# Rows of h of blocks 1 to 3: transposed by VectorE from quarters loaded back from memory, instead of by TensorE

### What is the reference?

```python
x = x + (0.6 * sigmoid(si[:, :, None] + sj[:, None, :] + b) + 0.4 * layernorm(x))   # si, sj from ctx_512
h = layernorm(x)
combine = top4_normalised(softmax(h @ gate_w.T))                                      # (rows, 16)
shared = (silu(h @ g.T) * (h @ u.T)) @ shared_down.T * sigmoid(h @ gate_vec.T)
for e in range(16):
    acc += (silu(h @ g_e.T) * (h @ u_e.T)) @ down_e.T * combine[:, e]
out = x + shared + acc
```

### What does the change do?

For blocks 1 to 3 the stores of h move one iteration forward, and four DMA per tile load the stored rows back, into the same ring, so that a partition holds a quarter of each of four rows. VectorE transposes the tile in 32x32 squares with one instruction into a ring of two tiles in SBUF; ScalarE and VectorE make the high and low parts from there, and not from a PSUM bank. TensorE keeps the transposes of block 0, which now read every fourth column; those of blocks 1 to 3 go, with their wait for the logits of the block before; the router takes a wait for the logits over. The order of the contraction changes (row 4q + m in place of 128m + q), and the host orders the weights of the gate, the up product and the router to match.

```diff
         coef = sb("coef", [P, 2, TILES], F32)
+        ht_rows = sb("ht_rows", [P, 2, H], F32)
         SMALL, FIRST, SECOND = 22528, 4 * BUF_W, 4 * RING * SH_BUF
...
             if t < TILES - GROUP:
                 return acc_first[:, t * H:(t + 1) * H]
             return acc_last[:, (t - TILES + GROUP) * H:(t - TILES + GROUP + 1) * H]
+        def turned_rows(t):
+            return ps_sy[t][:, :] if t < GROUP else ht_rows[:, t % 2, :]
         def wsh_part(s, part, lo):
...
                 sp.wait_ge(h_ready, t + 1)
                 sp.dma_start(h_dram[t * P:(t + 1) * P, :], hn_ring[:, t % GROUP, :]).then_inc(hn_out[t % GROUP], 16)
+            def load_quarters(t):
+                q = t % GROUP
+                sp.wait_ge(hn_out[q], (t // GROUP + 1) * 16)
+                for i in range(KC):
+                    src = h_dram[t * P:(t + 1) * P, i * P:(i + 1) * P].rearrange("(s r) f -> r s f", s=KC)
+                    sp.dma_start(hn_ring[i * P // KC:(i + 1) * P // KC, q, :].rearrange("r (s f) -> r s f", s=KC),
+                                 src).then_inc(quarters_in[q], 16)
             def store_out(t):
...
                 if s + RING + 1 < SLOTS:
                     load_chunk(s + RING + 1)
                 for g, base in BASE.items():
+                    if s == base + 6:
+                        for t in range(g * GROUP, (g + 1) * GROUP):
+                            store_h(t)
                     if s == base + 7:
                         for t in range(g * GROUP, (g + 1) * GROUP):
-                            store_h(t)
+                            load_quarters(t)
                 if s % SCH == 0 and s > 0:
                     for t in range(s // SCH * GROUP - GROUP, s // SCH * GROUP):
                         store_out(t)
...
                 act.wait_ge(chains_done, t // GROUP + 1)
                 if t >= GROUP:
-                    act.wait_ge(ht_done, t - GROUP + 1)
+                    act.wait_ge(ht_done, GROUP)
+                    at_least(act, turned, t - 2 * GROUP + 1)
                     act.wait_ge(hn_out[t % GROUP], t // GROUP * 16)
                 nc.scalar.activation(hn_ring[:, t % GROUP, :], rows_of(t), ACT.Identity,
                                      bias=mr[:, t:t + 1], scale=rstd[:, 1, t + GROUP:t + GROUP + 1]).then_inc(h_ready, 1)
...
             def shared_ht_hi(t):
-                act.wait_ge(ht_done, t + 1)
-                bank_of = ps_sy[t] if t < GROUP else ps_tr
+                if t < GROUP:
+                    act.wait_ge(ht_done, t + 1)
+                else:
+                    act.wait_ge(turned, t - GROUP + 1)
                 b, j = t // GROUP, t % GROUP
                 at_least(act, up_done, (b - HT_SLOTS + 1) * SCH)
                 nc.scalar.activation(sht[:, b % HT_SLOTS, 0, :, j * P:(j + 1) * P],
-                                     bank_of[:, :].rearrange("p (k t) -> p k t", k=KC), ACT.Copy).then_inc(hthi_done, 1)
+                                     turned_rows(t).rearrange("p (k t) -> p k t", k=KC), ACT.Copy).then_inc(hthi_done, 1)
             def shared_silu(s):
...
                     if s == base + 6:
                         h_rows(t + 2)
                         h_rows(t + 3)
-                    if s == base + 7:
+                    if s == base + 8:
                         shared_ht_hi(t)
-                    if s == base + 8:
-                        shared_ht_hi(t + 2)
+                        shared_ht_hi(t + 1)
                 for b, first in ROUTER_AT.items():
                     if s == first + 2:
                         gate_of(b)
                 shared_at_hi(s)
                 for g, base in BASE.items():
                     t = g * GROUP
-                    if s == base + 7:
-                        shared_ht_hi(t + 1)
                     if s == base + 8:
+                        shared_ht_hi(t + 2)
                         shared_ht_hi(t + 3)
...
             def shared_ht_lo(t):
-                bank_of = ps_sy[t] if t < GROUP else ps_tr
                 b, j = t // GROUP, t % GROUP
                 dve.wait_ge(hthi_done, t + 1)
                 v.tensor_tensor(sht[:, b % HT_SLOTS, 1, :, j * P:(j + 1) * P],
-                                bank_of[:, :].rearrange("p (k t) -> p k t", k=KC),
+                                turned_rows(t).rearrange("p (k t) -> p k t", k=KC),
                                 sht[:, b % HT_SLOTS, 0, :, j * P:(j + 1) * P], ALU.subtract).then_inc(htlo_done, 1)
+            def turn(t):
+                dve.wait_ge(quarters_in[t % GROUP], t // GROUP * KC * 16)
+                at_least(dve, htlo_done, t - 1)
+                v.transpose(ht_rows[:, t % 2, :].rearrange("p (m s r) -> p s m r", m=KC, s=KC),
+                            hn_ring[:, t % GROUP, :].rearrange("p (s f m) -> p s m f", s=KC, m=KC)).then_inc(turned, 1)
             def shared_product(s):
...
                     v.memset(act_buf[:, :], 0.0)
                 for g, base in BASE.items():
                     t = g * GROUP
-                    if s == base + 7:
-                        shared_ht_lo(t)
                     if s == base + 8:
+                        turn(t)
+                        turn(t + 1)
+                    if s == base + 9:
                         shared_ht_lo(t + 2)
+                        shared_ht_lo(t + 3)
                 shared_product(s)
                 shared_at_lo(s)
                 for g, base in BASE.items():
                     t = g * GROUP
-                    if s == base + 7:
+                    if s == base + 8:
+                        shared_ht_lo(t)
+                        turn(t + 2)
                         shared_ht_lo(t + 1)
-                    if s == base + 8:
-                        shared_ht_lo(t + 3)
+                        turn(t + 3)
                 if s % SCH == 0 and s > 0:
                     for t in range(s // SCH * GROUP - GROUP, s // SCH * GROUP):
                         keep_out(t)
...
             def transpose_rows(t):
                 pe.wait_ge(h_ready, t + 1)
-                bank_of = ps_sy[t] if t < GROUP else ps_tr
-                if t >= GROUP:
-                    pe.wait_ge(htlo_done, t)
+                rows = hn_ring[:, t, :].rearrange("p (q m) -> p m q", m=KC)
                 for k in range(KC):
-                    ins = pe.transpose(bank_of[:, k * P:(k + 1) * P], hn_ring[:, t % GROUP, k * P:(k + 1) * P], ident[:, :])
+                    ins = pe.transpose(ps_sy[t][:, k * P:(k + 1) * P], rows[:, k, :], ident[:, :])
                 ins.then_inc(ht_done, 1)
             def router(b):
                 pe.wait_ge(htlo_done, (b + 1) * GROUP)
+                at_least(pe, logits_kept, b)
                 pe.wait_ge(rwlo_done, 1)
                 for k in range(KC):
                     pe.matmul(ps_tr[:, :], rw_both[:, k, :], sht[:, b % HT_SLOTS, 0, k, :], start=k == 0, stop=False)
...
                 pe.wait_ge(shlo_done, PARTS * s + 1)
                 at_least(pe, prod_done, s - 1)
                 gate_or_up(s, 0, gate_done)
-                for g, base in BASE.items():
-                    if s == base + 7:
-                        pe.wait_ge(logits_kept, g)
-                        transpose_rows(g * GROUP)
-                    if s == base + 8:
-                        transpose_rows(g * GROUP + 2)
                 pe.wait_ge(shlo_done, PARTS * s + 2)
                 at_least(pe, silu_done, s)
                 gate_or_up(s, 1, up_done)
-                for g, base in BASE.items():
-                    if s == base + 7:
-                        transpose_rows(g * GROUP + 1)
-                    if s == base + 8:
-                        transpose_rows(g * GROUP + 3)
                 for g, first in ROUTER_AT.items():
                     if s == first:
                         router(g)
...
     a = lambda v: np.asarray(v)
-    gate_up = a(L0_ffn_shared_gate_up).reshape(2, SCH, P, KC, P).transpose(1, 4, 0, 3, 2).reshape(SCH, P, 2 * H)
+    gate_up = a(L0_ffn_shared_gate_up).reshape(2, SCH, P, P, KC).transpose(1, 3, 0, 4, 2).reshape(SCH, P, 2 * H)
     down = a(L0_ffn_shared_down).T.reshape(SCH, P, H)
     experts = a(L0_ffn_expert_gate_up)
     experts = np.concatenate([experts[:, I:], experts[:, :I]], axis=1)
...
         "in_ctx_t": a(ctx_512).reshape(TOKENS, D_CTX).T,
         "in_w_ij": a(L0_xattn_W).reshape(2, D_CTX).T,
         "in_bias": np.broadcast_to(a(L0_xattn_b).reshape(1, 1), (P, 1)),
-        "in_gate_t": router.reshape(LOGITS, KC, P).transpose(2, 1, 0),
+        "in_gate_t": router.reshape(LOGITS, P, KC).transpose(1, 2, 0),
         "in_sh": np.concatenate([gate_up, down], axis=2).reshape(SI, SH_W),
         "in_gu": experts.transpose(0, 2, 1),
         "in_dn": a(L0_ffn_expert_down).transpose(0, 2, 1),
```

More of the change, by code:

```diff
@@ L193, in build @@
         hn_out = [sem(f"hn_out{q}") for q in range(GROUP)]
+        quarters_in = [sem(f"quarters_in{q}") for q in range(GROUP)]
+        turned = sem("turned")
```

### Where does the old version spend its time?

One profiled execution on the slowest core, in us unless ns is written; L12 is line 12 of the kernel. 1 busy time (PEld: TensorE's weight loads), 2 busy tenths in 40 slices (PEclk: granted clock), 3 DMA queues, 4 the chain that ended last, 5 costly groups with the idle time before them and its releaser, 6 DMA issues.

```text
span 914.4 us, 19224 instructions
## 1 busy us (share of the span) xinstructions
PE 882.5 (97%) x4624; PEld 774.4 (85%) x4625; DVE 460.7 (50%) x943; ACT 399.2 (44%) x699; POOL 298.9 (33%) x374
## 2 busy tenths in 40 slices
PE   6899989999999999999999999999999999999993
PEld 4688868888888888888999999999999999999993
DVE  5776766447778755435424443344335444354221
ACT  4556453434333334424534544445345544445331
POOL 1000000000003777503344444444444454443442
PEclk9999999999999999999999999999999999999998
DMA  6722433322433354406647666676567666674442
GB/s 243 253 87 101 150 112 119 126 94 73 147 103 105 105 183 134 162 28 188 156 92 183 163 140 140 145 181 162 85 172 172 146 150 129 172 175 81 72 87 36
DMA packets 48355, 122.36 MB, mean 134 GB/s; under 512 B 8064, under 2 KB 8096, under 8 KB 48320
## 3 DMA queue, kind: packets, MB, share of 16 engines
q1 hardware_dynamic: 29440, 82.36, 26.9%
q0 software_dynamic: 18592, 39.04, 23.4%
q10 hardware_dynamic: 288, 0.52, 0.2%
HBM read 93.97 MB, written 27.94 MB: 133 GB/s over the span
## 4 chain that ended last, share of the span: by engine, by line
PE 94%; ACT 2%; DVE 2%; DMA 1%; issue 1%; POOL 0%; SPq 0%; ACTq 0%; POOLq 0%; DVEq 0%
PE ps_gu L1108 19%; PE ps_gu L1110 19%; PE ps_gu L1109 19%; PE ps_sy L1108 10%; PE ps_sy L1109 10%; PE ps_sy L1110 10%; PE ps_gu L1244 3%; PE ps_sy L1226 2%; PE ps_tr L1226 2%; DMA ctx_sb<-in_ctx_t 1%; PE ps_tr L1119 1%; DMA out_rows<-y_ring,scatter_row 1%; ACT hn_ring L398 0%; PE ps_tr L1128 0%; PE ps_tr L1127 0%
## 5 line engine op out<-in xcount | busy, mean ns | idle before, releaser
L1108 PE MATMUL ps_gu<-weights,ht_hi 128*128 x576 | 197.6, 343 | 0.6 <-DVE act_buf L1051 0.6
L1110 PE MATMUL ps_gu<-weights,ht_lo 128*128 x576 | 185.9, 323 | 0.0
L1109 PE MATMUL ps_gu<-weights,ht_hi 128*128 x576 | 185.6, 322 | 0.0
L1355 POOL DMA_INDIRECT out_rows<-y_ring,scatter_row x72 | 114.3, 1588 | 204.6 <-ACT y_ring L549 136.6
L1045 DVE TENSOR_TENSOR at_lo<-ps_gu,at_hi 128x384 fp32r<-128x384 f32 x72 | 40.1, 557 | 263.6 <-ACT at_hi L537 263.6
L1321 POOL DMA_INDIRECT slot_rows<-payload,slot_i x64 | 69.9, 1092 | 279.9 <-DVE slot_i L855 257.2
L1108 PE MATMUL ps_gu<-sht,wsh 128*128 128x512 f32 x352 | 139.2, 396 | 1.4 <-DVE sht L686 1.4
L1109 PE MATMUL ps_gu<-sht,wsh 128*128 128x512 f32 x352 | 138.4, 393 | 0.0
L1110 PE MATMUL ps_gu<-sht,wsh 128*128 128x512 f32 x352 | 138.3, 393 | 0.0
L549 ACT ACTIVATE y_ring<-ps_sy,scatter_row 128x512 f32<-128x512 f32 x72 | 49.6, 689 | 166.4 <-PE ps_sy L1110 105.4
L1108 PEld LDWEIGHTS ps_gu<-weights,ht_hi 128*128 128x128 f32 x576 | 108.7, 189 | 0.9 <-issue 0.9
(11 more groups left out here) (179 smaller groups left out, 1416.6 us busy)
## 6 DMA issues: line engine op xcount, KB each, us to landing
sh_stage<-in_sh SPq DMA_DIRECT2D x44, 768.0 KB, 4.3
stage<-in_gu SPq DMA_DIRECT2D x64, 352.0 KB, 4.8
stage<-in_dn SPq DMA_DIRECT2D x32, 256.0 KB, 4.7
h_rows<-hn_ring SPq DMA_DIRECT2D x16, 256.0 KB, 5.8
out_rows<-acc_first SPq DMA_DIRECT2D x12, 256.0 KB, 2.1
stage<-in_dn SPq DMA_DIRECT2D x16, 192.0 KB, 4.4
acc_first<-in_x SPq DMA_DIRECT2D x2, 1024.0 KB, 9.3
h_ring<-h_rows,gather_row POOLq DMA_INDIRECT x74, 3.6
```

Source lines behind the costliest of these rows:

```text
L1108: pe.matmul(dst, lhs_hi, rhs_hi, start=start, stop=False)
L1109: pe.matmul(dst, lhs_hi, rhs_lo, start=False, stop=False)
L1110: return pe.matmul(dst, lhs_lo, rhs_hi, start=False, stop=stop)
L1355: pool.indirect_dma_start(out, bass.IndirectOffsetOnAxis(ap=scatter_row[:, b, 0:1], axis=0), y_ring[:, b, :], None, bounds_check=TOKENS + ...
```

### What were the times without the change?

| what | value |
| --- | --- |
| median of 3 runs | 917.16 us (915.89 to 920.42) |
| the profiled execution's own time, and its span | 916.55 us, 914.4 us |
| mean granted clock of TensorE | 0.994 of full speed |
| busy, share of the span | TensorE 97%, VectorE 50%, ScalarE 44%, GpSimd 33% |
| the chain that ended last | TensorE 94%, ScalarE 2%, VectorE 2%, DMA 1% |
| busy from 80 to 100 us of the span | TensorE 20.00, VectorE 15.49, ScalarE 15.35 us |
| DMA share of 16 engines, 80 to 100 us | 0.39 |
| ScalarE, mean of a high part (weights, activations, rows) | 622, 632, 588 ns |
| store of a tile of h, issue to landing | 5.8 us (median of 16) |

### What was expected?

TensorE was taken to bound this stretch, its matmuls following each other without a gap outside a few waits. 917.2 - 10.2 (what goes) + 15 (what comes) = 922 us, range 910 to 930.

### Did it help?

New time over old: 1.0068, so slower.

| | before | after |
| --- | --- | --- |
| median of 7 runs | 917.16 us | 923.36 us (921.96 to 926.62) |
| after to before | | 1.0068 (95% interval 1.0049 to 1.0087) |
| profiled execution's own time, and its span | 916.55, 914.4 us | 926.62, 924.9 us |
| mean granted clock | 0.994 | 0.987 |
| VectorE busy | 460.7 us | 473.1 us |

The kernel became slower by 6.2 us. The profiled execution after is the longest of its seven, and its span is 10.5 us longer than that of before; 7.1 us of this arise in the stretch of the last row, where the change acts. Another 1.0 us lies ahead of it, and 2.4 us behind it, in parts that the change leaves nearly alone (the expert stage has the same work); no cause is shown for these.

The account below looks back on a forecast made before the run.

Parts of the forecast that it names:

- What goes: On TensorE, twelve transpose sets (6.1 us), the wait for block 1's logits (2.37 us) and its low clock (1.7 us): -10.2 us.
- The forecast of 907 to 909 us: Strongest other side: VectorE and ScalarE finish the split before the last turns, the router hardly waits; faster was given 0.22.
- The router's waits: TensorE waits for the last two low parts at the routers of blocks 1 to 3: about 4.5, 4.1, 2.1 us.
- the turn: VectorE's transpose of one tile, four per block: no turn cheaper than its 0.69 us passes.
- The low clock: On TensorE, behind the router's new waits: two or three lapses of the clock at 1.7 us.
- Late quarters: Risk: quarter loads start early enough, but sixteen issues per block may come late and add to the time; no size given.
- What comes: VectorE's turns and late low parts make TensorE wait at three routers, with clock lapses following: together +15 us.

### Why the forecast came out: the turns left TensorE, and the router inherited a wait

The main cause of the 6.2 us is a wait of TensorE that the change creates. Each block's router runs in iteration base+9 and needs the low parts of all four tiles. VectorE makes the last two only in that iteration, behind the next chunk's split and the norm chain, and TensorE stood 5.35, 4.62 and 1.96 us at the routers of blocks 1, 2 and 3. With the two low parts alone moved ahead of the split, all three waits vanished and the kernel took 909.0 us, against 916.1 us before in the same session. With the routers of blocks 1 and 2 alone put one iteration later it took 911.3 us.

Point by point, the forecast of 922 us (measured 923.36):

- What goes, 10.2 us forecast: twelve sets of transposes at 0.51 us (6.1 us), the wait of 2.37 us for the logits and the low clock behind it. It is borne out: with the low parts moved and the router's waits away, the stretch from block 0's router to the transposes of block 3's logits took 8.2 us less than before. Another wait, for VectorE's copy of the logits, grew by 1.75 us, from 1.25 to 3.00 us; without it some 10 us would be gained, as an estimate, for no run took that wait away. The forecast of 907 to 909 us for a kernel without router waits was thus near the 909.0 us measured. Its condition, that the split is done ahead of the last turns, did not come about by itself: in all three blocks the split ran behind the last turn.
- The router's waits, forecast 4.5, 4.1 and 2.1 us from the order of the lists (by the forecast's own end times the last two are 4.0 and 2.0): measured 5.35, 4.62 and 1.96 us. The order in VectorE's list was as counted.
- The term that was mis-sized is the turn. It was counted at 0.69 us, the length of VectorE's other passes over 128x512, which the forecast itself called the least that it could be; it took 1.086 us. Each block has four, two of them behind the activation product. Counted from the start of the iteration that holds the turns, the last turn of blocks 1, 2 and 3 ended at 11.98, 11.76 and 11.35 us, forecast 10.7. The split ended 3.1 us behind it, where 3.4 us had been counted, and so the last low parts came 1.1, 0.8 and 0.2 us late (in block 1 at 19.1 us, forecast 18.0). With every turn made twice, 12.9 us more of VectorE cost about 11 us of time, so the length of a turn does count.
- The low clock, forecast two or three lapses of 1.7 us: there were two, and they were longer. Behind the first wait the router's matmuls started 0.59 and then 0.43 us apart up to 122.69, where 0.226 us is the full clock; that is about 2.0 us lost, and 2.6 us behind the second. Behind the third wait 0.1 us was lost.
- Late quarters were named as a risk. No wait for them is seen; a load landed 2.5 us after its issue.
- Over the stretch from block 0's router to the transposes of block 3's logits: the gaps at the routers, less a matmul's pace (5.52 + 4.78 + 2.12 us), and the low clock (2.0 + 2.6 + 0.1 us) cost 17.1 us; the transposes (6.1 us), the old gap (2.5 us) and its low clock (1.7 us) gave back 10.3 us. That makes +6.8 us, where the two traces differ by 7.1 us and the medians by 6.2 us.
- What comes was thus forecast 2 us too low (15 against 17.1 us). That the time still lay within 1.4 us of the forecast is in part luck: the profiled execution, from which the 17.1 us are read, is the longest of its seven, and the median lies 3.3 us below it.

The Trainium skill, "Vector Engine (DVE) Microarchitecture Reference", section 3.8, has the transposing front end "pipelined to sustain one element per cycle per lane". If a subtraction over as many elements is taken as going at that rate, the trace does not agree for this fp32 form: 512 elements per lane took 1.086 us, 1.6 times the subtraction's 0.686 us. Whether the four-element stride of the input or the type makes the difference was not tried.

### What carries over to other kernels?

Work taken off the engine that bounds the kernel is a gain only if its result still comes in time: look up the first consumer of the moved work, and where the last producer of its input stands in its engine's list. Here two subtractions of 0.65 us per block, placed behind a split and a chain that had time, turned 7 us of gain into 6 us of loss. And when one wait of the bounding engine goes, look at what it meets next; here a wait for another copy of VectorE's grew by 1.75 us.

### What did the hardware show that was not expected?

The length of a wait alone did not tell whether TensorE's clock fell behind it. It fell behind waits of 5.35 and 4.62 us, behind 2.37 us before the change, and, with the routers of blocks 1 and 2 one iteration later, behind 2.82 us (granted clock 0.69 from 133.3 to 138 us) and 2.17 us. Behind the 2.82 us the first five matmuls still ran at the full pace, and the next ones started 0.40 to 0.43 us apart. It stayed full behind 1.96 us, and also behind 3.00 us with the low parts moved ahead of the split, where the next matmuls ran at the usual pace (granted clock 1.00 from 125 to 130 us). Each of these is one profiled execution. With the routers later, four executions of the same kernel had mean clocks of 0.992 to 0.996 and took 915.61 to 909.22 us, the longest at the lowest clock, so the clock can differ from one execution to the next.

A 32x32-square transpose of 128x512 fp32 with a four-element input stride cost VectorE 1.04 to 1.09 us over the 36 turns of two traces, more than any of its other passes of that size (0.68 to 0.74 us on average).
